# The start of a fused audio kernel: one item's scale factors raised and spread ahead of its block, fewer unread products, large constants loaded behind x

## The chip, the cores and the metric

One core of a Trainium2 chip runs the whole program in one launch. The metric is the device time of one launch in microseconds, the median of three runs. The engines are named as in the profile: PE (TensorE, with PEld its weight loads), DVE (VectorE), ACT (ScalarE), POOL (GpSimd) and SP (the queue that issues most transfers). A q behind a name (SPq, ACTq) is that engine's sequencer issuing something.

## What is computed

The input x is 16 items x 32 channels x 750 steps. Three layers follow one another, the last two added to their input:

```python
h = _L0_tok_ref(x, ...)          # step differences, two exponential averages (forward, backward), 32 -> 128
h = h + _L0_attn_ref(_layernorm(h, axis=-1), ...)   # 8 heads, decayed causal scores without a softmax, silu gate
h = h + _L0_ffn_ref(_layernorm(h, axis=-1), ...)    # 8 experts, 1024 chosen rows each, gelu
```

The first `_layernorm` divides every step's 128 features by their deviation. Since h before it is a linear map of 32 smoothed channels, the kernel never writes those features for the norm. It works out each step's variance from the 32 channels, raises it to -0.5 (the reciprocal deviation), and scales the 32 channels by it before the projections.

## The kernel before, in words

There are two stages. Stage 1 (token layer and attention, up to the rows that the experts read) takes about the first half of the time, and stage 2 (choice of rows and experts) the rest. The change touches only the first 50 us of stage 1.

**Blocks and items.** The 16 items are held four to a block: 4 x 32 channels fill the 128 partitions. For a block, DVE makes differences (`smooth_diff`), a forward and a backward scan (`smooth_forward`, `smooth_backward`) and their sum (`smooth_sum`, into `smooth`). PE multiplies `smooth` by a 128 x 128 matrix (`norm_units`), DVE multiplies the product by `smooth` (`norm_products`, into `prod`), PE sums over the channels of each item (`variance_unit`), and DVE adds a constant (`variances`, into `var_tok`, 125 partitions x 6 chunks x 4 items). POOL raises `var_tok` to -0.5 in three pieces of 8 columns (`first_rstd`, into `rstd_tok`). DVE repeats each value 32 times (`spread_rstd`, into `rstd_wide`). PE transposes that, six 125 x 128 tiles (`spread_units`, units r0 and r1). DVE multiplies the transposed values by `smooth` (`norm_rows`, into `s_norm`), and ACT keeps the values themselves (`keep_rstd`, into `rstd_rows`), since the bias needs them as a row.

**Items.** SP then copies an item's 32 rows of `s_norm` and its row of `rstd_rows` into `e_in`, twice each, for partitions 0 and 64 (`load`; it copies the item's rows of `smooth` into `r_in` first). PE makes gates, queries, keys and values from `e_in` (`gate_units`, `feature_units`, `token_units`, `last_token_unit`), then scores, their product with the values, and the output (`scores`, `values`, `output_units`).

**What sets the order.** Every engine has its own program, written out in order. `unit_order` (line 70) gives PE's results to the four PSUM banks in turn, and `claim` makes PE wait until the result four places earlier was read. `all_steps` runs the steps from n = -1: step -1 prepares item 0 (its gates, features and first scores) and the norms of block 1, step 0 works on item 0 and prepares item 1, and so on.

**The start.** SP loads the first 559 columns of the constants, then the identity into `o_rhs`, then the other 3349 columns (1.67 MB), then two bias rows. ACT loads x in four pieces of 375 KB. PE waits for all of the constants in `projection_weights` (line 389), and POOL before `first_rstd`. Between the parts of block 0's norm, PE runs products that nobody reads (`keep_warm(n)`, line 394: n products of 128 x 512, two records each in the profile): 8 while POOL raises, 11 while `s_norm` and `e_in` are made, and in step -1 4 ahead of the value units and 4 ahead of the first scores, 27 in all.

```python
            norm_units(0)
            projection_weights()
            variance_unit(0)
            keep_warm(8)
            spread_units(0)
            keep_warm(11)
            pe.wait_ge(setup_act, 4)
```

Of the kernel before, what the change touches and what calls it, by code (L numbers as in the profile page):

```python
# [11 lines left out]
ALU = mybir.AluOpType  # L12
# [3 lines left out]
B, CH, T, D = 16, 32, 750, 128  # L16
# [53 lines left out]
def unit_order():  # L70

    order = [("n0", 0), ("n1", 0), ("w", 0), ("r0", 0), ("r1", 0)]
    for n in range(-1, B + 1):
# [5 lines left out]
        if own:  # L79
            order += [("a0", n)]  # L80
        if after:
            order += [("u0", n + 1), ("u1", n + 1)]
        if n in VARIANCE_AT:
# [91 lines left out]
def program(nc, x, w1, b1, w2, b2, consts, bias_row, out):  # L175
# [7 lines left out]
    with ExitStack() as ctx:  # L183
# [48 lines left out]
        rstd_tok = s1("rstd_tok", [C, NC, PER_BLOCK])  # L232
        rstd_wide = s1("rstd_wide", [C, NC, PER_BLOCK, CH])
        s_norm = [s1(f"s_norm{k}", [128, T]) for k in range(2)]
        rstd_rows = [s1(f"rstd_rows{k}", [128, T]) for k in range(2)]
# [36 lines left out]
        rstd1_done = sem("rstd1_done")  # L272
        rstd_spread = sem("rstd_spread")
        normed = sem("normed")
        e_loaded = [sem(f"e_loaded{k}") for k in range(PER_BLOCK)]
# [41 lines left out]
        def _(sp):  # L317

            sp.dma_start(cst[:, 0:FIRST], consts[:, 0:FIRST]).then_inc(embedding_in, 16)
            ident_at = CONSTS["ident"][0]  # L320
            sp.dma_start(o_rhs[:, 0:D], consts[:, ident_at:ident_at + D]).then_inc(embedding_in, 16)
            sp.dma_start(cst[:, FIRST:], consts[:, FIRST:]).then_inc(consts_in, 16)
            for at in (0, 64):
# [3 lines left out]
            def load(it):  # L327
# [8 lines left out]
                for at in (0, 64):  # L336
                    sp.dma_start(r_in[slot][at:at + CH, :], smooth[mine, j, :]).then_inc(r_loaded[slot], 16)
                sp.wait_ge(normed, 2 * j + 2)
                sp.wait_ge(read["r1"], j + 1)
                if j:  # L340
                    sp.wait_ge(filled["u2"], it - PER_BLOCK + 1)
                    sp.wait_ge(filled["g1"], it - PER_BLOCK + 1)
                for at in (0, 64):
                    sp.dma_start(e_in[slot][at:at + CH, :], s_norm[j % 2][mine, :]).then_inc(e_loaded[slot], 16)
                    sp.dma_start(e_in[slot][at + CH:at + CH + 1, :],
                                 rstd_rows[j % 2][lo:lo + 1, :]).then_inc(e_loaded[slot], 16)

# [19 lines left out]
        def _(pe):  # L367
# [178 lines left out]
            variance_unit(0)  # L546
            keep_warm(8)
            spread_units(0)
            keep_warm(11)
            pe.wait_ge(setup_act, 4)  # L550

            def step(n, own, after, before, last):
# [8 lines left out]
                if n < 0:  # L561
                    keep_warm(4)

# [12 lines left out]
                if n < 0:  # L576
                    keep_warm(4)

# [13 lines left out]
        def _(act):  # L592
# [85 lines left out]

            keep_rstd(0)

            def step(n, own, after, before, last):
                if own is not None:
                    copy_scores(own, 1)
                if after is not None:
                    gates(after)
                    features(after, 1)

                if own is not None:
# [20 lines left out]
        def _(pool):  # L709
# [21 lines left out]
            def first_rstd(j, pieces=range(3)):  # L731

                if 0 in pieces:
                    pool.wait_ge(read["w"], j + 1)
                    if j:
                        pool.wait_ge(rstd_spread, j)
                n = NC // 3
                for k in pieces:
                    pool.tensor_tensor(rstd_tok[:, k * n:(k + 1) * n, :].rearrange("p c b -> p (c b)"),
                                       var_tok[:, k * n:(k + 1) * n, :].rearrange("p c b -> p (c b)"),  # L740
                                       const("half", C)[:, 0:n * PER_BLOCK], ALU.pow).then_inc(rstd1_done, 1)
# [41 lines left out]
        def _(dve):  # L783
# [46 lines left out]
            def spread_rstd(j):  # L830
                dve.wait_ge(rstd1_done, 3 * (1 + j))
                if j:
# [3 lines left out]
                                .broadcast_to([C, NC * PER_BLOCK, CH])).then_inc(rstd_spread, 1)  # L836

            def norm_rows(j):
                if j >= 2:
                    for k in range(PER_BLOCK):  # L840
                        dve.wait_ge(e_loaded[k], (j - 1) * 64)
# [86 lines left out]
            variances(0)  # L928
            smooth_backward(1)
            smooth_sum(1)  # L930
            spread_rstd(0)
# [695 lines left out]
```

## Time and profile before

| what | value |
|---|---|
| time, median of 3 runs | 617.19 us (617.14 to 628.96) |
| the profiled execution: its own time | 622.11 us |
| its span (first to last instruction) | 620.3 us |
| busy: PE, PEld, DVE, ACT, POOL | 83%, 58%, 61%, 47%, 57% |
| granted TensorE clock, mean | 0.913 |

The span is the time from the first to the last instruction of the one profiled execution, and its own time is 1.8 us more. In the profile's pages a timeline row gives the start, the duration (of the whole group, where several instructions are merged, xN), the engine, the line, and what is written from what. In brackets stands the idle time before it and what ended it. A name ending in a digit has lost its digit there (`e_in` for `e_in0`).

### The profile page before, as it was taken

Reading aid. Unit: us, or ns where it says so; the run is one execution under the profiler, and the core shown is the slowest. Engines: PE = TensorE matmul, PEld = TensorE weight load, DVE = VectorE, ACT = ScalarE, POOL = GpSimd, SP = SyncE. Lnnn points to the kernel's source line nnn. Section 1 sums busy time; section 2 is a strip of 40 time slices with the busy share of each in tenths; the row PEclk is TensorE's granted clock in tenths of the full one; section 3 lists DMA queues with packets and bytes.
Section 4 is the critical chain, followed back from the end, with each engine's and each line's share of the span. In section 5 each row is a group of like instructions: output and inputs, shape, how many; then the busy total and the mean of one; then the engine's idle time right before and its main releaser. Section 6 shows DMA issues by size and latency. Waiting matters only on the chain. (4 is left out here: it accounts for less than half of the span.)

```text
span 620.3 us, 15127 instructions
## 1 busy us (share of the span) xinstructions
PE 518.0 (83%) x6275; PEld 357.9 (58%) x6275; DVE 377.9 (61%) x830; ACT 290.6 (47%) x621; POOL 353.9 (57%) x242
## 2 busy tenths in 40 slices
PE   5999999999999999999629885496978778787880
PEld 2546676777677767776526554355556465554560
DVE  5305449666876666666637888778755858564200
ACT  1125565556555656666214551146455453464630
POOL 9414675558665966666400000746777777777764
PEclk9999999989999999999958996579889797897995
DMA  6030011322233223331241000114253443434332
GB/s 245 0 85 6 4 39 50 87 67 72 64 85 79 70 75 86 81 80 54 78 118 54 2 0 2 38 38 61 48 75 65 63 79 50 70 65 63 40 29 22
DMA packets 45144, 37.05 MB, mean 60 GB/s; under 512 B 5842, under 2 KB 39186, under 8 KB 44948
## 3 DMA queue, kind: packets, MB, share of 16 engines
q1 hardware_dynamic: 33236, 25.82, 15.6%
q0 software_dynamic: 11264, 8.72, 10.5%
q10 hardware_dynamic: 576, 1.54, 0.6%
q8 instruction: 50, 0.82, 0.6%
q14 instruction: 18, 0.15, 0.1%
HBM read 12.86 MB, written 16.96 MB: 48 GB/s over the span
## 5 line engine op out<-in xcount | busy, mean ns | idle before, releaser
L728 POOL TENSOR_TENSOR prob<-prob,cst 125x1000 f32<-125x1000 f32 x48 | 106.1, 2210 | 94.8 <-ACT prob L631 94.8
L1379 POOL DMA_INDIRECT out<-y,idx_add x64 | 100.2, 1565 | 40.8 <-DVE y L1588 26.1
L1359 POOL DMA_INDIRECT taken<-rows_dram,idx x64 | 65.1, 1018 | 96.3 <-DVE idx L1543 77.1
L1235 PE MATMUL bank<-takenT,w_sb 128*128 128x512 f32 x128 | 74.8, 715 | 7.9 <-ACT hidden L1330 5.8
L1530 DVE TENSOR_TENSOR slot_hot<-numbers,bank 125x4096 bf16<-125x4096 bf16 x18 | 79.0, 4414 | 0.0
L631 ACT COPY prob<-ps_score 125x1000 f32<-125x1000 f32 x48 | 47.6, 992 | 51.5 <-PE ps_score L422 51.5
L1247 PE MATMUL bank<-w_sb,hidden 128*128 128x128 f32 x512 | 61.4, 278 | 8.6 <-ACT hidden L1330 8.6
L1247 PEld LDWEIGHTS bank<-w_sb,hidden 128*128 128x128 f32 x512 | 58.4, 192 | 17.4 <-ACT hidden L1330 16.9
L1330 ACT ACTIVATE hidden<-bank,b_sb 128x512 f32<-128x512 f32 x64 | 43.1, 686 | 43.7 <-PE bank L1235 42.7
L852 DVE TENSOR_TENSOR prob<-ps_score,cst 125x1000 f32<-125x1000 f32 x48 | 56.9, 1185 | 9.3 <-PE ps_score L422 9.3
L422 PE MATMUL ps_score<-q_pair,k_feat 32*125 32x250 f32 x768 | 55.7, 404 | 0.0
L1584 DVE TENSOR_TENSOR y_sum<-bank,b_sb 128x512 f32<-128x512 f32 x16 | 11.0, 690 | 71.8 <-PE bank L1247 71.6
L1208 PE MATMUL bank<-block_val,slot_hot 125*128 125x16 bf16 x768 | 28.3, 179 | 31.2 <-DVE slot_hot L1530 31.2
L448 PE MATMUL bank<-prob,v_split 125*32 125x125 f32 x1536 | 52.7, 278 | 0.0
L1235 PEld LDWEIGHTS bank<-takenT,w_sb 128*128 128x128 f32 x128 | 25.5, 223 | 45.8 <-ACT hidden L1330 29.6
L1208 PEld LDWEIGHTS bank<-block_val,slot_hot 125*128 125x128 bf16 x768 | 27.4, 118 | 32.2 <-DVE slot_hot L1530 24.4
L448 PEld LDWEIGHTS bank<-prob,v_split 125*32 125x32 f32 x1536 | 39.6, 111 | 8.3 <-issue 8.1
L865 DVE TENSOR_TENSOR attn<-bank,gate 128x250 f32<-128x250 f32 x48 | 19.9, 414 | 36.7 <-PE bank L448 36.7
L422 PEld LDWEIGHTS ps_score<-q_pair,k_feat 32*125 32x125 f32 x768 | 35.0, 186 | 11.7 <-issue 10.5
L888 DVE TENSOR_TENSOR k_tok<-bank,cst 125x256 f32<-125x256 f32 x48 | 18.7, 418 | 36.2 <-PE bank L491 36.2
L1299 ACT ACTIVATE takenN<-taken 128x128 f32<-128x128 f32 x64 | 26.3, 485 | 22.0 <-DMA taken<-rows_dram,idx 22.0
L491 PE MATMUL bank<-w_raw,e_in 34*125 34x256 f32 x192 | 36.2, 402 | 0.0
(179 smaller groups left out, 932.5 us busy)
## 6 DMA issues: line engine op xcount, KB each, us to landing
rows_dram<-row_sb SPq DMA_DIRECT2D x16, 404.3 KB
out<-row_sb SPq DMA_DIRECT2D x16, 375.0 KB
w_sb<-in_L_ffn_W SPq DMA_DIRECT2D x16, 256.0 KB, 2.8
r_in<-smooth SPq DMA_DIRECT2D x32, 93.8 KB, 3.5
e_in<-s_norm SPq DMA_DIRECT2D x32, 93.8 KB, 2.1
cst<-in_consts SPq DMA_DIRECT2D x1, 1674.5 KB
xin<-in_x ACTq DMA_DIRECT2D x4, 375.0 KB, 7.7
taken<-rows_dram,idx POOLq DMA_INDIRECT x64, 2.6
```

The lines of the kernel that those rows point to most:

```text
L422: m = pe.matmul(ps_score[0:C, g, t * 2 * C:(t + 1) * 2 * C], k_feat[it % 2][rows, mine], q_pair[it % 2][rows, :, mine], start=True, stop=T ...
L448: m = pe.matmul(out[rows, t * C:(t + 1) * C], v_split[it % 2][:, first_of(b) + t, e * D + 32 * g:e * D + 32 * g + 32], prob[no % 2][:, g, ...
L631: act.copy(prob[no % 2][:, 2:4, :, :, :].rearrange("p g t e i -> p g (t e i)"), ps_score[0:C, 2:4, 0:BATCH * 2 * C]).then_inc(high_copied, 1)
L728: pool.tensor_tensor(high, high, const("mask", C).rearrange("p (g i) -> p g i", g=4)[:, 2:4, :].unsqueeze(2) .broadcast_to([C, 2, BATCH, 2 ...
L852: dve.tensor_tensor(prob[no % 2][:, 0:2, :, :, :].rearrange("p g t e i -> p g t (e i)"), ps_score[0:C, 0:2, 0:BATCH * 2 * C].rearrange("p ...
L1208: m = pe.matmul(ps_idx[:, 0:2 * G], slot_hot[it.slot][:, t // RUN, :, t % RUN], block_val[it.slot][:, t // RUN, :, t % RUN], start=(t == 0 ...
L1235: pe.matmul(ps_H[u % 2][:, :], w1_sb[it.slot][:, f * 128:(f + 1) * 128], takenT[:, k * 512:(k + 1) * 512], start=True, stop=True).then_inc ...
L1247: m = pe.matmul(ps_Y[k][:, g * D:(g + 1) * D], hidden[:, f, (4 * k + g) * 128:(4 * k + g + 1) * 128], w2_sb[it.slot][:, f, :], start=(f == ...
L1330: act.activation(hidden[:, f, k * 512:(k + 1) * 512], ps_H[u % 2][:, :], ACT.Gelu, bias=b1_sb[it.slot][:, f:f + 1]).then_inc(hidden_done, 1)
L1359: pool.indirect_dma_start(out=taken[it.slot][:, g, :], out_offset=None, in_=rows_dram[:, :], in_offset=bass.IndirectOffsetOnAxis(ap=idx[it ...
L1379: pool.indirect_dma_start(out=out_rows[:, :], out_offset=bass.IndirectOffsetOnAxis(ap=idx_add[it.slot][:, g:g + 1], axis=0), in_=y[it.slot ...
L1530: dve.tensor_tensor(slot_hot[it.slot][:, runs, :, :], slot_nos.broadcast_to([C, n, 128, RUN]), slots[:, runs].broadcast_to([C, n, 128, RUN ...
```

## The change

1. `unit_order` gives the transposes r0 and r1 of block 0 their banks after g0, g1, q1, k1 of item 0. On PE `spread_units(0)` moves into step -1, behind the gates and half of the features of item 0.
2. POOL raises block 0's values by item and no longer by chunk: item 0 alone (6 columns), item 1 alone (6), items 2 and 3 (12).
3. A short way for item 0: DVE repeats its values 32 times (`first_rows`, into `rstd_first`, 125 x 192), PE transposes six 125 x 32 tiles into `ps_score`, DVE multiplies by `smooth` on 32 partitions, ACT copies one partition into `rstd_rows[1]`, and SP's first load reads these. `first_rows` stands on DVE ahead of `smooth_sum(1)`. The whole block is spread and normed afterwards as before, for items 1 to 3.
4. The unread products are 2 + 5 ahead of step -1 and 2 within it: 9 where there were 27.
5. SP waits for the first piece of x before it issues the large constants.

```diff
-    order = [("n0", 0), ("n1", 0), ("w", 0), ("r0", 0), ("r1", 0)]
+    order = [("n0", 0), ("n1", 0), ("w", 0)]
...
         if after:
+            if n < 0:
+                order += [("r0", 0), ("r1", 0)]
             order += [("u0", n + 1), ("u1", n + 1)]
...
+            sp.wait_ge(x_in[0], 16)
             sp.dma_start(cst[:, FIRST:], consts[:, FIRST:]).then_inc(consts_in, 16)
...
-                sp.wait_ge(normed, 2 * j + 2)
-                sp.wait_ge(read["r1"], j + 1)
+                if it:
+                    sp.wait_ge(normed, 2 * j + 2)
+                    sp.wait_ge(read["r1"], j + 1)
+                else:
+                    sp.wait_ge(first_normed, 2)
+                    sp.wait_ge(first_kept, 2)
+                source = j % 2 if it else 1
...
-            keep_warm(8)
-            spread_units(0)
-            keep_warm(11)
+            keep_warm(2)
             pe.wait_ge(setup_act, 4)
+            pe.wait_ge(first_spread, 1)
+            for k in range(2):
+                for c in range(HALF):
+                    m = pe.transpose(ps_score[0:CH, k, chunk(c)], rstd_first[:, k * HALF + c, :], ident[0:C, 0:C])
+                m.then_inc(first_turned, 1)
+            keep_warm(5)
...
                 if n < 0:
-                    keep_warm(4)
+                    spread_units(0)
...
                 if n < 0:
-                    keep_warm(4)
+                    keep_warm(2)
...
-            keep_rstd(0)
+            for k in range(2):
+                act.wait_ge(first_normed, k + 1)
+                act.copy(rstd_rows[1][0:1, half_of(k)], ps_score[0:1, k, 0:HALF * C]).then_inc(first_kept, 1)
...
                     gates(after)
                     features(after, 1)
+                if n < 0:
+                    keep_rstd(0)
...
+                if j == 0:
+                    for lo, hi in ((0, 1), (1, 2), (2, PER_BLOCK)):
+                        pool.tensor_tensor(rstd_tok[:, :, lo:hi], var_tok[:, :, lo:hi],
+                                           const("half", C)[:, 0:NC * (hi - lo)].rearrange("p (c b) -> p c b", c=NC),
+                                           ALU.pow).then_inc(rstd1_done, 1)
+                    return
...
+            def first_rows():
+                dve.wait_ge(rstd1_done, 1)
+                dve.tensor_copy(rstd_first[:, :, :], rstd_tok[:, :, 0:1].broadcast_to([C, NC, CH])).then_inc(first_spread, 1)
+                for k in range(2):
+                    dve.wait_ge(first_turned, k + 1)
+                    dve.tensor_tensor(s_norm[1][0:CH, half_of(k)], ps_score[0:CH, k, 0:HALF * C],
+                                      smooth[0:CH, 0, half_of(k)], ALU.mult).then_inc(first_normed, 1)
...
             def norm_rows(j):
+                if j == 1:
+                    dve.wait_ge(e_loaded[0], 64)
...
             smooth_backward(1)
+            first_rows()
             smooth_sum(1)
```

How PE's instructions stand in a row between the end of `variance_unit(0)` and the first gates, with the semaphores that each waits for. Before (L397 unread products, L477 the block's transposes, L499 gates):

```order
L397 MATMUL ps_score<-cst 128x512 x8
L477 MATMUL bank<-cst,rstd_wide 128x125 [waits rstd_spread]
L477 MATMUL bank<-cst,rstd_wide 128x125 x2
L477 MATMUL bank<-cst,rstd_wide 128x125 [waits read_n0]
L477 MATMUL bank<-cst,rstd_wide 128x125 x2
L397 MATMUL ps_score<-cst 128x512 x11
L499 MATMUL bank<-e_in,w_raw 128x375 [waits read_n1,e_loaded0,setup_act]
```

And now (L410 unread products, L565 item 0's own transposes, L512 gates):

```order
L410 MATMUL ps_score<-cst 128x512 x2
L565 MATMUL ps_score<-cst,rstd_first 32x125 [waits first_spread,setup_act]
L565 MATMUL ps_score<-cst,rstd_first 32x125 x5
L410 MATMUL ps_score<-cst 128x512 x5
L512 MATMUL bank<-e_in,w_raw 128x375 [waits e_loaded0]
```

The block's transposes are gone from here, item 0's stand in their place with 2 unread products ahead of them and 5 behind, where there were 8 and 11.

PE in step -1, from the second gate instruction to the first scores. Before (L486 features, L491 values, L422 scores):

```order
L499 MATMUL bank<-e_in,w_raw 128x375 [waits read_w]
L486 MATMUL bank<-e_in,w_raw 128x375 [waits read_r0]
L486 MATMUL bank<-e_in,w_raw 128x375 [waits read_r1]
L397 MATMUL ps_score<-cst 128x512 x4
L491 MATMUL bank<-w_raw,e_in 125x256 [waits read_g1,read_g0]
L491 MATMUL bank<-w_raw,e_in 125x256 x3
L486 MATMUL bank<-e_in,w_raw 128x375 [waits read_q1]
L486 MATMUL bank<-e_in,w_raw 128x375 [waits read_k1]
L397 MATMUL ps_score<-cst 128x512 x4
L422 MATMUL ps_score<-q_pair,k_feat 125x250 [waits read_k1]
```

And now (L499 features, L490 the block's transposes, L504 values, L435 scores):

```order
L512 MATMUL bank<-e_in,w_raw 128x375 [waits read_n0]
L499 MATMUL bank<-e_in,w_raw 128x375 [waits read_n1]
L499 MATMUL bank<-e_in,w_raw 128x375 [waits read_w]
L490 MATMUL bank<-cst,rstd_wide 128x125 [waits read_g0,rstd_spread]
L490 MATMUL bank<-cst,rstd_wide 128x125 x2
L490 MATMUL bank<-cst,rstd_wide 128x125 [waits read_g1]
L490 MATMUL bank<-cst,rstd_wide 128x125 x2
L504 MATMUL bank<-w_raw,e_in 125x256 [waits read_k1,read_q1]
L504 MATMUL bank<-w_raw,e_in 125x256 x3
L499 MATMUL bank<-e_in,w_raw 128x375 [waits read_r0]
L499 MATMUL bank<-e_in,w_raw 128x375 [waits read_r1]
L410 MATMUL ps_score<-cst 128x512 x2
```

The block's transposes took the place of 4 unread products; the value units wait for the readers of the features in place of those of the gates, and the features behind them for the readers of the transposes.

On DVE, before, from the constant added to the variances to the first value unit:

```order
L826 TENSOR_SCALAR var_tok<-bank,b_eps 125x24 [waits filled_w]
L803 SCALAR_TENSOR_TENSOR bwd<-keep,last_diff,diff 128x750 [waits diff_done]
L809 TENSOR_TENSOR smooth<-fwd,bwd 128x750 [waits bwd_done,fwd_done]
L834 COPY rstd_wide<-rstd_tok 125x768 [waits rstd1_done]
L844 TENSOR_TENSOR s_norm<-bank,smooth 128x375 [waits filled_r0]
```

And now:

```order
L853 TENSOR_SCALAR var_tok<-bank,b_eps 125x24 [waits filled_w]
L830 SCALAR_TENSOR_TENSOR bwd<-keep,last_diff,diff 128x750 [waits diff_done]
L867 COPY rstd_first<-rstd_tok 125x192 [waits rstd1_done]
L870 TENSOR_TENSOR s_norm<-ps_score,smooth 32x375 [waits first_turned] x2
L836 TENSOR_TENSOR smooth<-fwd,bwd 128x750 [waits bwd_done,fwd_done]
L861 COPY rstd_wide<-rstd_tok 125x768 [waits rstd1_done]
L881 TENSOR_TENSOR s_norm<-bank,smooth 128x375 [waits filled_r0]
```

Three instructions for item 0 stand ahead of the sum of block 1 and of the block's own spread.

## Rows read from the trace of the kernel before

**Rows 1.** The page: busy time by engine, granted clock in tenths (40 slices).

```profile
PE 518.0 (83%) x6275; PEld 357.9 (58%) x6275; DVE 377.9 (61%) x830; ACT 290.6 (47%) x621; POOL 353.9 (57%) x242
PEclk9999999989999999999958996579889797897995
```

**Rows 2.** Timeline, 0 to 16 us: start, duration, engine, line, what from what.

```profile
4.90 0.94 DVE L792 TENSOR_TENSOR diff<-xin 128x749 f32<-128x749 f32 x1 [3.24 <-DMA xin<-in_x]
11.06 2.87 PE L460 MATMUL bank<-smooth,a_blk 128*128 128x375 f32 x4 [1.41 <-ACT b_eps L605]
13.85 1.92 PE L391 MATMUL ps_score<-cst,wec_d 128*33 128x512 f32 x4
```

**Rows 3.** Busy time by stretch, 3 to 12 us; last three columns: clock, DMA share, GB/s.

```profile
3.00:5.00 2.00, 0.00 (x0) 0.00 (x0) 0.10 (x1) 1.26 (x1) 1.83 (x4) 1.00 1.04 384
11.00:12.00 1.00, 0.94 (x2) 0.66 (x3) 0.43 (x1) 0.41 (x3) 0.94 (x2) 1.00 0.19 72
```

**Rows 4.** Timeline, 18 to 33 us.

```profile
18.25 9.89 PE L397 MATMUL ps_score<-cst 128*128 128x512 f32 x16
18.43 0.24 DVE L826 TENSOR_SCALAR var_tok<-bank,b_eps 125x24 f32<-125x24 f32 x1 [2.17 <-PE bank L468]
18.82 6.21 POOL L739 TENSOR_TENSOR rstd_tok<-var_tok,cst 125x8 f32<-125x8 f32 x3 [2.98 <-DVE var_tok L826]
23.51 0.34 PEld L397 LDWEIGHTS ps_score<-cst 128*128 128x128 f32 x1 [0.52 <-issue]
24.11 0.19 PEld L397 LDWEIGHTS ps_score<-cst 128*128 128x128 f32 x1 [0.26 <-issue]
25.07 0.56 DVE L834 COPY rstd_wide<-rstd_tok 125x768 f32<-125x768 f32 x1 [3.67 <-POOL rstd_tok L739]
27.97 0.80 PE L477 MATMUL bank<-cst,rstd_wide 125*128 125x125 f32 x6
28.49 1.00 DVE L844 TENSOR_TENSOR s_norm<-bank,smooth 128x375 f32<-128x375 f32 x2 [2.87 <-PE bank L477]
29.08 0.93 ACT L672 COPY rstd_rows<-bank 128x375 f32<-128x375 f32 x2 [12.08 <-DVE s_norm L844]
30.08 0.51 SPq L344 DMA_DIRECT2D e_in<-s_norm  x1
32.14 0.81 SPq L345 DMA_DIRECT2D e_in<-rstd_rows  x1
```

**Rows 5.** The line and operation of POOL's power, and its second use (6 columns).

```profile
L739 POOL TENSOR_TENSOR rstd_tok<-var_tok,cst x12: 1624/1628/2997, 18.8 to 215.1; 125x8 f32<-125x8 f32 x12
L747 POOL TENSOR_TENSOR row_sb<-moments,cst 125x6 f32<-125x6 f32 x16 | 21.2, 1325 | 8.7 <-DVE moments L908 7.8
```

**Rows 6.** The tile e_in on SP, 30 to 33.1 us: its transfers' landing.

```profile
DMA to landing us min/median/max: 1.9/2.0/2.1
```

**Rows 7.** Timeline, 38 to 55 us: step -1 and the start of step 0.

```profile
38.16 0.90 PE L499 MATMUL bank<-e_in,w_raw 34*128 34x375 f32 x4
41.09 0.51 ACT L624 COPY k_feat<-bank 128x375 f32<-128x375 f32 x1
43.25 1.13 PE L491 MATMUL bank<-w_raw,e_in 34*125 34x256 f32 x8
44.22 0.80 PE L486 MATMUL bank<-e_in,w_raw 34*128 34x375 f32 x4
48.58 1.13 PE L422 MATMUL ps_score<-q_pair,k_feat 32*125 32x250 f32 x16
53.70 0.90 PE L499 MATMUL bank<-e_in,w_raw 34*128 34x375 f32 x4
```

**Rows 8.** Timeline of PE and granted clock by stretch, 61 to 68 us.

```profile
61.50 1.89 PE L448 MATMUL bank<-prob,v_split 125*32 125x125 f32 x32
66.72 1.07 PE L448 MATMUL bank<-prob,v_split 125*32 125x125 f32 x32
62.00:64.00 2.00, 2.00 (x36) 1.51 (x32) 0.42 (x1) 0.76 (x3) 0.54 (x1) 0.50 0.03 8
```

More of the change, by code:

```diff
@@ L233, in program @@
         rstd_wide = s1("rstd_wide", [C, NC, PER_BLOCK, CH])
+        rstd_first = s1("rstd_first", [C, NC, CH])
         s_norm = [s1(f"s_norm{k}", [128, T]) for k in range(2)]
@@ L273, in program @@
         rstd_spread = sem("rstd_spread")
+        first_spread = sem("first_spread")
+        first_turned = sem("first_turned")
+        first_normed = sem("first_normed")
+        first_kept = sem("first_kept")
         normed = sem("normed")
@@ L343, in load @@
                 for at in (0, 64):
-                    sp.dma_start(e_in[slot][at:at + CH, :], s_norm[j % 2][mine, :]).then_inc(e_loaded[slot], 16)
+                    sp.dma_start(e_in[slot][at:at + CH, :], s_norm[source][mine, :]).then_inc(e_loaded[slot], 16)
                     sp.dma_start(e_in[slot][at + CH:at + CH + 1, :],
-                                 rstd_rows[j % 2][lo:lo + 1, :]).then_inc(e_loaded[slot], 16)
+                                 rstd_rows[source][lo:lo + 1, :]).then_inc(e_loaded[slot], 16)
             load(0)
```

## The prediction

> **What bounds the kernel now.** I read the page first. PE is busy 83% of the span [rows 1], and no other engine is near it, so in the long run the time is the length of PE's own program. The change does nothing to that program after step -1. Its question is only when step 0 may begin. So I read the timeline of the first 55 us, and looked on PE for what the real products wait for.
>
> It shows one chain. The first piece of x has landed at 4.90, and the products of `norm_units` begin at 11.06 [rows 2]. `var_tok` is there at 18.43 + 0.24 = 18.67, POOL raises from 18.82 to 25.03, DVE has spread by 25.07 + 0.56 = 25.63, but PE begins the transposes only at 27.97, because 8 unread products stand ahead of them in its program until then [rows 4]. DVE's `s_norm` is done at 29.49, ACT's rows at 30.01, and SP issues four transfers from 30.08, the last at 32.14 [rows 4]. That one lands 2.0 to 2.1 later [rows 6], at 34.2. The gates begin at 38.16 [rows 7]: 11 unread products hold PE for 4.0 us more than the data needs. In step -1 the gates to the first scores take 48.58 - 38.16 = 10.42 us [rows 7], of which 8 unread products are by far the most. So 6 us of the start are PE's own filling, and the rest is the chain through POOL, DVE, ACT and SP.
>
> The filling is not all waste. A weight load of these products takes 0.34 us at 23.51 and 0.19 at 24.11, and the 16 records take 9.89 us in all [rows 4]: seven of 0.86 (18.2 to 24.2) and nine of 0.43 make 9.9. The granted clock reads 1.00 in every stretch here [rows 3], so that column does not tell this step; the durations do: one of PE's two levels, 1.2 GHz, before about 24.1, and the other, 2.4 GHz, after. PE had then run unread products without a break since 18.25, for 5.9 us.
>
> **Part by part.** The profiled execution took 622.11 us (span 620.3), 4.9 above the median of 617.19. I make the sum within the span and take it off both.
>
> *A, up to the gates of item 0.* `var_tok` at 18.67 as before. POOL's first power took 3.00 us, the others 1.62 each for 8 columns, so its first use is dearer by 1.37; 6 columns cost 1.33 elsewhere [rows 5]. Item 0's piece: 1.33 + 1.37 = 2.70, at most 3.0, so it is done at 21.5. DVE's scan of block 1, begun right behind `var_tok`, is over by then. The copy of 192 columns is not in the trace; 768 took 0.56 and 24 took 0.24 [rows 4], so 0.3: 21.85. PE's 2 unread products (four records of 0.86) run to 21.6, so PE is waiting. Six transposes took 0.80 at the upper level [rows 4]; I take 1.6 at the lower, with first results 0.8 after their start (0.52 at the upper). DVE's halves of 0.50 then end at 23.2 and 24.0, as the columns are as many as before on fewer partitions, and ACT's of 0.47 at 24.5. SP issues from 24.55, and by the same spacing (32.14 + 2.1 - 30.08 = 4.2) the last transfer lands at 28.7. From 23.4 PE also has 5 unread products, ten records: 4.3 us at the upper level, to 27.7, or 8.6 at the lower, to 32.0, and 0.5 to hand over. So the gates begin between 28.7 (the transfer decides) and 32.5 (the products do, all slow). If the rise comes again 5.9 us after dense work begins (23.4), it comes at 29.3: seven records of 0.86 and three of 0.43 end at 30.7, gates at 31.2. The 2 products ahead may count for something, so I take 30.6. **A: 30.6 - 38.16 = -7.6, ends -9.5 and -5.7.**
>
> The Trainium skill, "TensorE: Matmul & The Clock Gate", section "Part 1: The HAM clock gate", says that the slow level is the default, that sustained work lifts it, and that the moment moves from run to run; by it the rise could as well come earlier, and A would be up to 1.9 larger.
>
> *B, gates to first scores.* Let the gates begin at S. In the trace gates and features end at S + 1.53, and ACT has read the last feature at 41.60 = S + 3.44 [rows 7]. Before, four unread products covered this wait. Now the block's transposes fill 0.8 of it, with DVE's `s_norm` (1.0) and ACT's rows (0.93) behind. The values wait for that same read: S + 3.5, and the features behind them end 1.77 later (45.02 - 43.25 [rows 7]), S + 5.3; their own wait, ACT's rows at S + 3.44 + 0.93 = S + 4.4, is over. Two unread products, 1.7 + 0.2 to hand over: scores at S + 7.1 against S + 10.42. **B: -3.3.** POOL's three pieces together cost about 6.3, as before (the columns are 24 either way), so the block's own spread is ready at 25.7, long before S + 1.8. ACT's table load for the gates falls into the wait for the transfer, as before.
>
> *C, what less filling costs.* With 2.8 us of light work and waiting in step -1 the lower level may return. The trace has such a fall: between 62 and 64 the granted clock is 0.50, and the 32 products of `values` take 1.89 there and 1.07 at 66.72 [rows 8]; PE had sent small tiles and waited before it. The dip costs 0.8 there and, by the same ratio, as much again on the 1.1 us of products next to them: 1.5 or so. In step -1 the work from the values to the scores is 3.6 us, so a fall costs 0 to 3.1. The nearest row is the dip: **C: +1.5, ends 0 and +3.1.**
>
> *D, the constants behind x.* The transfers run at full share from 3 to 5 and at 0.19 from 11 to 12 [rows 3], so all of the start's 3.5 MB is there at about 11.2, the large constants among it. But they stand behind 0.34 MB on SP's queue, about as much as x's first piece, so x meets the same traffic until it has nearly landed. I take -0.1, ends -0.4 and 0. The price: 1.67 MB now start after 4.9 + 0.4. At 384 GB/s [rows 3] that is 4.4 us, behind the rest of x until about 7, so they land near 11.5 in place of 11.2, and PE wants them at 13.85 [rows 2]. SP's next work, item 0's `r_in`, waits for `smooth` anyway. Cost 0.
>
> The Trainium skill, "DMA: Bandwidth & Descriptors", section "Queues, rings and completion order", says that each transfer engine takes turns between the queues that have work; by that, holding one back would hand x up to its turn. The 384 GB/s of rows 3 while x lands fit a shared medium, and the sum would be 0.3 better.
>
> *Moved waits.* Item 1's `e_in` now waits for the block's rows, S + 4.4 = 35.0, and lands 4.2 later at 39.2. Its gates come 15.5 after S before [rows 7] and 12.2 now: 42.8. Slack 3.6, so 0. Items 2 and 3 need as much of SP each (four transfers issued in 3 us [rows 4], and `r_in`), while their gates come about 15 apart. `smooth_sum(1)` moves to about 24 and is first read after the first scores, near 38: 0.
>
> **Sum:** -7.6 - 3.3 + 1.5 - 0.1 = -9.5 us. The span becomes 610.8, the profiled execution 612.6, the median 607.7, which is 1.5% less. A measurement of this kernel can tell about 2% (12.3 us) from no change.
>
> **Rivals.**
> 1. *The level rises early and holds.* Then the transfer decides: A -9.5, B -3.3, C 0, D -0.4: -13.2, 604.0. For it: the rise at 24.1 would only have to stay where it is. Against it: the transposes and a wait of 0.3 now stand just ahead of that moment. Chance 0.15.
> 2. *The held constants are late.* If they land past 13.85, every us beyond it is added. 2.5 late beyond that, for two queues draining worse than in rows 3, gives 610.2. Against it: 2.3 us of slack. Chance 0.06.
> 3. *PE stays at the lower level (slower than before).* Place: from the gates on into items 0 and 1. Products of the same kind take 1.89 / 1.07 = 1.77 as long there; with all that is not PE's, about 1.7. The saving without C is 11.0, so it decides from 11.0 / 0.7 = 16 us at that level. At 25 us: +17.5 - 11.0, 623.7. For it: 18 of 27 fillers are gone. Against it: the trace's dips are followed by full level within about 4 us [rows 8]. Chance 0.05.
> 4. *The change does not do what it says:* the start is shorter, but a later wait on a fixed time takes it back. It would give 615 to 617. Against it: from step 0 on nothing waits for a transfer older than one step. Chance 0.04.
>
> **How the numbers follow.** The forecast has 0.70. Its own ends, 30.6 replaced by 32.5 and C by 3.1, give -5.9, 611.3; the first rival gives 604.0. I widen both a little for what three runs leave open: 603.3 to 612.3. Faster by over 2% means under 604.85: nearly all of rival 1, 0.14. Slower by over 2% means over 629.5, only the worst of rival 3: 0.02. Within 2%: 0.84.
>
> **What the profile after would show.** A right: first piece of POOL near 2.7 us, `s_norm` for item 0 by 24.0, last `e_in` by 28.7, gates near 30.6, with unread products right up to them. If instead the gates wait for the transfer, it is rival 1. B right: scores 7.1 after the gates. C: the weight loads of the last 2 unread products 0.86 apart (fallen) or 0.43 (held). D: first difference at 4.8 to 4.9, and no wait on PE at the projections near 13.85. The forecast is wrong if the gates begin outside 28.5 to 32.5, if item 1's gates wait for `e_in`, or if the steps after 0 are longer than before.

## The result and the profile after

The changed kernel takes 615.61 us in the median of 20 runs (609.64 to 621.7), the kernel before 622.54 us in 20 runs (617.11 to 628.96). The ratio is 0.9888 with a 95% interval of 0.9855 to 0.9921: 1.1% faster. That is within the 2% that were called no change, but clear of noise. The forecast was 607.7 us. The three runs of before that it started from had a median of 617.19; twenty have 622.54. The medians are of all runs, while the ratios leave out the runs that are more than 1.5% above the fastest of the same kernel.

The profiled execution took 617.47 us (span 615.5) where before's took 622.11 (620.3), so 4.8 us of span are gone. The page of the changed kernel:

```profile
span 615.5 us, 15074 instructions
PE 511.8 (83%) x6245; PEld 361.1 (59%) x6245; DVE 379.1 (62%) x833; ACT 291.7 (47%) x623; POOL 354.1 (58%) x242
PEclk9988999899999999999755795589889798897995
```

PE's share is what it was [rows 1]. The clock row has changed in the middle: behind the unbroken 9s of stage 1, before has 58996579 and after has 755795589. There is less clock in the slices from about 292 to 354 us, far from anything that the change touches.

The timeline of the start, PE's real products and what they wait for:

```profile
5.09 0.94 DVE L819 TENSOR_TENSOR diff<-xin 128x749 f32<-128x749 f32 x1 [3.43 <-DMA xin<-in_x]
14.05 1.80 PE L404 MATMUL ps_score<-cst,wec_d 128*33 128x512 f32 x4
17.11 1.96 PE L410 MATMUL ps_score<-cst 128*128 128x512 f32 x4
17.29 0.24 DVE L853 TENSOR_SCALAR var_tok<-bank,b_eps 125x24 f32<-125x24 f32 x1 [0.84 <-PE bank L481]
20.41 0.26 DVE L867 COPY rstd_first<-rstd_tok 125x192 f32<-125x192 f32 x1 [1.19 <-POOL rstd_tok L761]
20.82 0.80 PE L565 MATMUL ps_score<-cst,rstd_first 125*32 125x125 f32 x6 [1.74 <-DVE rstd_first L867]
21.46 4.46 PE L410 MATMUL ps_score<-cst 128*128 128x512 f32 x10
22.90 0.51 SPq L357 DMA_DIRECT2D e_in<-s_norm  x1
26.95 0.90 PE L512 MATMUL bank<-e_in,w_raw 34*128 34x375 f32 x4 [1.03 <-DMA e_in<-rstd_rows]
30.55 2.07 PE L504 MATMUL bank<-w_raw,e_in 34*125 34x256 f32 x8 [1.21 <-ACT k_feat L641]
33.80 3.10 PE L410 MATMUL ps_score<-cst 128*128 128x512 f32 x4
36.83 1.13 PE L435 MATMUL ps_score<-q_pair,k_feat 32*125 32x250 f32 x16
41.95 0.90 PE L512 MATMUL bank<-e_in,w_raw 34*128 34x375 f32 x4
```

Read it from the brackets. Unread products no longer lead up to the gates: PE waits for the last piece of `e_in`, and the gates begin at 26.95, where they began at 38.16 [rows 7]. The first scores come at 36.83 instead of 48.58, 11.75 us earlier. The four records at 17.11 take 0.49 each and not 0.86 [rows 4]: PE was at its upper level before 17 us in this execution, and at 24.1 in before's.

From there to the end of stage 1 the distance stays: PE's products for item 0's states lie 11.7 us ahead of before's, those for item 15's 11.85, and the thresholds of stage 2's search begin 11.79 us ahead. Then 7 us go again, in the 16 rounds of the search. One engine, one line, before (L1409) and after (L1447):

```profile
324.21 0.22 DVE L1409 SCALAR_TENSOR_TENSOR thresholds<-cst,width,low 128x3 f32<-128x3 f32 x1
328.13 0.22 DVE L1409 SCALAR_TENSOR_TENSOR thresholds<-cst,width,low 128x3 f32<-128x3 f32 x1
331.87 0.22 DVE L1409 SCALAR_TENSOR_TENSOR thresholds<-cst,width,low 128x3 f32<-128x3 f32 x1
334.78 0.22 DVE L1409 SCALAR_TENSOR_TENSOR thresholds<-cst,width,low 128x3 f32<-128x3 f32 x1
```

```profile
312.42 0.22 DVE L1447 SCALAR_TENSOR_TENSOR thresholds<-cst,width,low 128x3 f32<-128x3 f32 x1
316.34 0.22 DVE L1447 SCALAR_TENSOR_TENSOR thresholds<-cst,width,low 128x3 f32<-128x3 f32 x1
320.26 0.22 DVE L1447 SCALAR_TENSOR_TENSOR thresholds<-cst,width,low 128x3 f32<-128x3 f32 x1
324.18 0.22 DVE L1447 SCALAR_TENSOR_TENSOR thresholds<-cst,width,low 128x3 f32<-128x3 f32 x1
```

A round takes 3.92 us or 2.91. In before two are long (3.92 and 3.74), in after nine are, the last of them 3.74. Busy time and clock by stretch, changed kernel, first round and first short one (third column from the right is the granted clock):

```profile
312.40:316.30 3.90, 3.64 (x13) 3.13 (x12) 2.68 (x13) 1.67 (x5) 0.00 (x0) 0.50 0.79 187
347.50:350.40 2.90, 2.49 (x13) 1.64 (x12) 2.56 (x11) 1.50 (x4) 0.00 (x0) 1.00 0.00 0
```

A long round is one at a granted clock of 0.50, that is 1.2 GHz. The chain of work that ended last shows what it consists of (start, length, what; x is the number of instructions):

```profile
317.20 1.91 PE bank L1185 x4
319.33 0.43 PE bank L1197 x2
319.76 1.06 PE bank L1185 x2
```

L1185 is this stage's own filling, 2 unread products ahead of a round's sums and 1 behind, which were to keep the clock up; L1197 is the last of the sums. At the lower level the filling lasts longer than the counting it hides behind (DVE's count is complete at 318.25, PE is free at 319.12), and the sums wait for it. So the profiled 4.8 us are 11.8 saved in the start less 7.0 in the search. Was the second the change's doing?

### The profile page after: what moved, and what is told of

It is laid out like the page before. It is cut to its first block, busy times and chain, and to the rows that moved or that the text cites. A ratio compares the mean times of both kernels' runs of the same rounds, so it can differ in the third digit from the quotient of the medians.

```text
span 615.5 us, 15074 instructions
## 1 busy us (share of the span) xinstructions
PE 511.8 (83%) x6245; PEld 361.1 (59%) x6245; DVE 379.1 (62%) x833; ACT 291.7 (47%) x623; POOL 354.1 (58%) x242
## 3 DMA queue, kind: packets, MB, share of 16 engines
q1 hardware_dynamic: 33236, 25.82, 15.8%
## 4 chain that ended last, share of the span: by engine, by line
PE 30%; DVE 11%; ACT 6%; issue 2%; POOL 1%; ACTq 0%; DVEq 0%
PE bank L1285 10%; PE bank L1273 10%; DVE slot_hot L1568 6%; PE bank L1185 4%; ACT hidden L1368 3%; ACT L1368 2%; PE bank L1246 2%; ACT scratch_act L1318 1%; POOL out L1417 1%; PE bank L1197 1%; DVE y_sum L1622 1%; DVE y L1626 1%; PE bank L1194 1%; PE bank L1229 1%; ACT scratch_act_part L1320 1%
## 5 line engine op out<-in xcount | busy, mean ns | idle before, releaser
L435 PE MATMUL ps_score<-q_pair,k_feat 32*125 32x250 f32 x768 | 55.7, 404 | 0.0
L435 PEld LDWEIGHTS ps_score<-q_pair,k_feat 32*125 32x125 f32 x768 | 35.0, 186 | 11.8 <-issue 10.5
L1185 PE MATMUL bank<-cst 128*128 128x256 f32 x96 | 41.3, 555 | 0.0
L504 PE MATMUL bank<-w_raw,e_in 34*125 34x256 f32 x192 | 37.2, 413 | 1.2 <-ACT k_feat L641 1.2
```

The lines of the kernel that those rows point to most:

```text
L435: m = pe.matmul(ps_score[0:C, g, t * 2 * C:(t + 1) * 2 * C], k_feat[it % 2][rows, mine], q_pair[it % 2][rows, :, mine], start=True, stop=T ...
L1185: pe.matmul(banks[7][:, 0:256], const("centre"), const("projections")[:, 0:256], start=True, stop=True)
```

## The experiments

Two theories and a question. **L** says that the number of long rounds is chance, the same for both kernels, and that the start saves 7 to 12 us in every run. **R** says that the shorter start puts the rounds at the lower level. The question is which part of the change saves what. Twelve runs followed, of eight edited kernels and the changed one; each run has a name, such as fill_only. Each execution also has its mean granted clock, and in the seven profiles without added filling between the stages this goes with the rounds: 0.905 to 0.913 with two or three long rounds, 0.884 to 0.890 with seven to nine.

**The changed kernel again** (after_again and after_third, no edit).

> The changed kernel unaltered, to see what differs from one execution to the next. Theory L (the clock's level in the 16 search rounds of stage 2 is chance): the first scores are again near 36.8 us, every later event of stage 1 keeps its distance to them, and the number of slow rounds (3.92 us against 2.91) is another than the 9 of the first profile; each one fewer takes 1.0 us off. Theory R (the shorter start itself puts the rounds at the lower level): again about 9 slow rounds, and the time again near 617. Against the kernel before, both say 6 to 8 us less.

> The changed kernel unaltered a third time, for the share of runs with few slow search rounds (mean granted clock 0.900 or more): 24 of 57 runs of the kernel before, 12 of 26 of the changed one so far. Theory L: about half again, and a time of 609 to 618 us, each class 7 to 8 us below the same class of the kernel before. Theory R (the change puts the rounds at the lower level): nearly none.

Measured: 612.48 us (6 runs; ratio 0.9857, 0.9799 to 0.9916) and 613.71 us (12 runs; 0.9891, 0.9842 to 0.9941). The first scores came at 37.49 and 36.82, and long rounds were three and two instead of nine, spans 610.9 and 608.8. Over all runs of which the clock is known, both classes counted: 35 of 74 of the kernel before are at 0.900 or more, mean 619.1 us, the other 39 have a mean of 625.9. Of the changed kernel 18 of 38 are, mean 611.0, and the other 20 have 617.6. The shares are the same (47% each), and each class is 8.1 to 8.3 us faster in the mean; with only those runs that the ratios count, the second class is 6.8 us faster (623.6 and 616.8). R is out: two more executions of the same kernel had two and three long rounds where the first had nine.

The upper class of the kernel before is itself of two kinds: 21 of its 35 runs are at 0.915 with a mean of 617.1 us, and 13 at 0.913 with 622.3. The profiled execution, 622.11 us at 0.913, is of the second kind. The changed kernel's 18 have no such second group. They are 6.1 us below the first kind and 11.3 below the second, which agrees with the spans of before and after_third, both with two long rounds: 620.3 - 608.8 = 11.5. So the saving is 6 or 11 us, where L had said 7 to 12. What tells the two kinds apart comes below, under the search.

**Fewer fillers alone (fill_only), early rows with more filling (fill_back).**

```diff
-            keep_warm(8)
+            keep_warm(5)
             spread_units(0)
-            keep_warm(11)
+            keep_warm(5)
```

with 1 and 2 in place of 4 and 4 in step -1, in the kernel before.

> The kernel before with fewer unread products alone: 5, 5, 1 and 2 in place of 8, 11, 4 and 4. If most of the saving is PE's filling, the gates of item 0 follow their transfer near 31 (38.16 before, 26.95 after the whole change) and the first scores come near 38 to 39 (48.58 before, 36.83 after): 9 to 10 of the 11.75 us. If the early rows of item 0 carry the saving, fewer than 4 us. Time against before: 6 to 10 us less if the rounds of the search come out alike.

In the changed kernel, fill_back. It is not the early rows alone: 17 unread products stand in it, 2, 11, 0 and 4, where the kernel before has 27.

```diff
-            keep_warm(5)
+            keep_warm(11)
...
-                    keep_warm(2)
+                    keep_warm(4)
```

> The changed kernel with 11 and 4 unread products where it has 5 and 2. PE begins them near 21.5 and they last 9.4 us at the upper level, so the gates come near 31.4 in place of 26.95, and the scores 6.2 us later than after the change, near 43. So the early rows alone, without the cut filling behind them, give about 5 of the 11.75 us.

Measured: fill_only 616.78 us (ratio 0.9903, 0.9865 to 0.9941), gates at 30.86, scores at 40.28. fill_back 618.87 us (0.9953, 0.991 to 0.9997), scores at 45.25. PE in fill_only:

```profile
24.64 0.86 PE L477 MATMUL bank<-cst,rstd_wide 125*128 125x125 f32 x6 [2.90 <-DVE rstd_wide L834]
25.34 4.46 PE L397 MATMUL ps_score<-cst 128*128 128x512 f32 x10
30.86 0.90 PE L499 MATMUL bank<-e_in,w_raw 34*128 34x375 f32 x4 [1.06 <-issue]
```

Set against the profiled 48.58, four numbers edited give 8.3 of 11.75 us. But the level rose early here (the ten records at 17.20 take 4.54) and late there, and before_warm below, the early case of the kernel before, has its scores at 45.04. Like with like, the filling gives 4.8 us (45.04 to 40.28) and the early rows on top of it 3.5 (to 36.82). fill_back, where the level rose late, keeps 3.3 us of the late case (48.58 to 45.25). The gates come another 3.9 us forward with the early rows (30.86 to 26.95). With 11 products behind the early rows they stand at 32.99, against 28.78 with 5 (after_warm_2 below, also a late rise): 4.2 us of the early rows' worth are hidden by filling. Both expectations were too good: the scores of fill_only came 1.3 us later than the 39 expected and saved 8.3 us instead of 9 to 10, and those of fill_back came at 45.25 instead of near 43. The early rows without any cut in the filling were not run.

**The constants issued at once** (const_early, the changed kernel without `sp.wait_ge(x_in[0], 16)`).

> The changed kernel with the large constants issued at once, not behind x. The first difference of x begins within 0.2 us of 5.0, and everything after it too: no change in time that can be measured (under 0.3 us). A rival, that holding the constants back gives x a faster way, would show a later first difference by 0.5 us or more.

The first difference begins at 5.17 (5.09 and 5.12 with the wait, 4.90 before). So holding the constants back does not bring x sooner. The time, 617.56 us, is above the changed kernel's, with all ten runs in the lower class. With steady rounds, below, the difference is gone.

**The search entered at the upper level.** In the changed kernel PE idles 12.6 us between stage 1's last product and stage 2's first, and enters the search at 0.50:

```profile
307.24 1.48 PE L1170 MATMUL bank<-cst,logits 125*128 125x125 f32 x6 [12.60 <-PEq L1022]
300.00:304.00 4.00, 0.00 (x0) 0.00 (x0) 0.00 (x0) 0.20 (x1) 0.00 (x0) 0.50 0.35 98
```

Into this gap:

```diff
             all_steps(step)
+            keep_warm(14)
...
+            keep_warm(6)
             pe.wait_ge(edges_set, 3)
...
+            keep_warm(1)
             pe.wait_ge(ends_done, 2)
```

in the changed kernel (after_warm), in the kernel before (before_warm), and in the one with early constants (const_early_warm). The first 14 are of 128x512, the 6 and the 1 of 128x256.

> The changed kernel with unread products where PE idles between the stages: 14 of 128x512 behind stage 1's last values, 6 and 1 of 128x256 between the first operations of stage 2. Theory L (the search rounds are slow because PE enters them at its lower level after 12 us of idling, and comes out of it at a chance moment): all 16 rounds take 2.91 us, the search 46.6 us where it took 56.5, 50.4 and 49.5, and the time is 2.8 to 10 us below the changed kernel's, near 606 to 608, with nearly all its spread gone. If instead the level falls whatever PE did before, rounds of 3.92 remain and the time stays near 612 to 617.

> The same products in the kernel before. Search 46.6 us, time 612 to 618. The difference to the changed kernel with them is then the start alone: theory L says 7 us where the level in the start rises early in both, 11 to 12 us where it rises late in the kernel before, so 9 to 10 in the median. If the start's saving were lost again by something that the change itself does, it would be 7 us or less, as in the first comparison.

> The changed kernel with those products and the large constants issued at once. Its ten runs without them all lay at 615 us or above. Theory L: that was chance of the rounds, and with the rounds steady it lies within 1 us of the changed kernel with the same products. A rival, that holding the constants back is worth something in itself: 2 us or more slower than it.

Measured: after_warm 609.4 us (0.9819 of the kernel before, 0.9763 to 0.9875), before_warm 615.95 (0.9918, 0.9875 to 0.9961), const_early_warm 609.31. All rounds in the three profiles are short, 47.7 us for the search instead of 49.4 to 56.6 (46.6 expected). The time and its spread missed the expectation a little: 606 to 608 us with nearly no spread were expected of after_warm, and its six runs lie from 607.5 to 613.7, those of its repetition below from 604.9 to 615.2. PE in after_warm, and clock by stretch:

```profile
294.27 12.19 PE L410 MATMUL ps_score<-cst 128*128 128x512 f32 x28
307.12 0.83 PE L1171 MATMUL bank<-cst,logits 125*128 125x125 f32 x6 [0.66 <-PEq L1023]
307.79 2.76 PE L1178 MATMUL bank<-cst 128*128 128x256 f32 x12
```

```profile
300.00:320.00 20.00, 17.63 (x73) 10.61 (x72) 11.20 (x41) 5.51 (x15) 0.00 (x0) 1.00 0.46 124
```

Without work between the stages the granted clock falls to 0.50 there, and with it it stays at 1.00. The pair differs by 6.6 us in the median, and by 6.9 in the profiles (search begins at 319.0 and 312.1). I had expected 9 to 10 of theory L and had given "7 or less" to a loss that the change itself causes. The profiles decide between the two: in before_warm the level rose early, as in after_warm, and that alone makes the kernel before faster. Its gates come at 34.62 in place of 38.16, and item 1's states 14.0 us behind item 0's in place of 15.6, 5.1 us in all. That is also what lies between the two kinds of upper-class runs of the kernel before (617.1 and 622.3): they are most likely the early and the late rise. The gates are 7.8 us apart in the pair (34.62 and 26.80), item 0's states 6.8 and the search 6.9, so nothing is lost behind item 0. What is lost ahead of it is the lower level in step -1, which in after_warm reaches into the first scores (2.03 us for 1.13). That nine of before_warm's twelve runs lay within 2 us of each other, at 615.2 to 616.9, while the kernel before without the filling was often of the later kind, I can't explain. const_early_warm equals after_warm, so part 5 of the change is worth nothing that these runs can tell, and that const_early was in the lower class ten times of ten (and fill_only nine times of twelve) stays without a cause.

**The waits of the start filled** (tight, and again as tight_again). On top of after_warm:

```diff
-            keep_warm(2)
+            keep_warm(3)
...
-            keep_warm(5)
+            keep_warm(6)
...
                     spread_units(0)
+                    keep_warm(1)
```

and, in tight_early, six products of 128x128 ahead of `norm_units(0)` as well.

> The changed kernel with the products between the stages, and three more in the start, each in a wait of PE: 3 in place of 2 ahead of the first item's transposes, 6 in place of 5 behind them, and 1 behind the block's transposes in step -1. If PE's lower level in step -1 comes from its waits there (1.9 us for the transfer, 1.2 us for ACT's reading), gates to scores take 7.1 us in place of 9.9 to 10.6 and the time falls by 2.5 to 3.5 us against the changed kernel with steady rounds. If the level falls there whatever fills the waits, or the products only delay what is behind them, the time is the same or up to 1 us more.

> As the one before, with 6 unread products of 128x128 in PE's wait for x's sum (9.9 to 11.2 us). If the early or late rise in the start depends on what PE did there, the variances come at 17.1 or earlier in the profile and the runs lie closer together; if it is chance, nothing changes beyond 0.5 us.

> The changed kernel with the products between the stages, again and on this chip, to compare the two others with: 607 to 610 us, search 47.7 us, gates to scores 9.9 to 10.6 us.

> The changed kernel with products between the stages and three more in the start, again, beside the changed kernel on one chip: 604 to 609 us in nearly all runs, 5 to 8 us below the changed kernel's median, gates to scores 7.2 us.

Measured: tight 606.72 us (0.9784, 0.9735 to 0.9833) and again 606.87 (0.9794, 0.9737 to 0.985), tight_early 606.13 (0.9776, 0.9717 to 0.9835), after_warm_2 609.09 (0.9794, 0.9733 to 0.9854). PE in step -1 of tight:

```profile
27.25 0.90 PE L512 MATMUL bank<-e_in,w_raw 34*128 34x375 f32 x4 [0.18 <-DMA e_in<-rstd_rows]
29.48 1.03 PE L410 MATMUL ps_score<-cst 128*128 128x512 f32 x2
30.85 1.13 PE L504 MATMUL bank<-w_raw,e_in 34*125 34x256 f32 x8 [0.34 <-ACT k_feat L643]
32.54 1.99 PE L410 MATMUL ps_score<-cst 128*128 128x512 f32 x4
34.45 1.13 PE L435 MATMUL ps_score<-q_pair,k_feat 32*125 32x250 f32 x16
```

The values take 1.13 us (2.07 in the changed kernel), the two products 1.99 (3.10), and gates to scores 7.20 (7.21 in tight_again) against 9.88, 10.12 and 9.87 in the three profiles of the changed kernel. So three products in three waits, 1.7 us for DVE's copy, 1.0 for the transfer and 1.2 for ACT's reading, spare 2.7 us of lower level. They went in together, so which of them holds the level is not shown. The median falls by 2.4 us, from six runs each that overlap (after_warm_2 604.9 to 615.2, tight 606.5 to 608.5). Against the changed kernel on the same chip, tight_again is 6.8 us faster (606.87 and 613.71), and 11 of tight's 12 runs lie at 605.0 to 608.5. So tight is faster than both kernels; the profiles give 2.7 of the 6.8 us to the start, and the rest goes with the filling between the stages.

tight_early rises early in its profile (variances at 16.34, the first gates at 26.0, scores at 33.21), but shows that the filling between the stages is no guarantee:

```profile
307.00:310.00 3.00, 2.49 (x12) 1.64 (x12) 2.72 (x14) 1.51 (x5) 0.00 (x0) 0.93 0.99 192
310.00:313.90 3.90, 3.90 (x13) 3.13 (x12) 2.54 (x12) 1.50 (x4) 0.00 (x0) 0.50 0.42 138
```

Its first round ran at the upper level and the second at the lower, as did the next seven (the last of them in part), and two of its six runs had a mean clock of 0.905 and took 611.0 and 611.5 us. One of tight_again's had 0.898 and took 616.0. So the level can fall in the rounds although PE enters them at the upper one. That the runs would lie closer together did not come true (604.3 to 611.5). Six runs don't settle whether tight_early beats tight.

## Why the prediction was off

**The step that failed** is the last one of the sum: "I make the sum within the span and take it off both". The sum, -9.5 us, was read from a profiled execution of 622.11 us and taken off a median of 617.19, as if the same saving lay in both. It does not. The profiled execution is of the kind in which the level rises late, and 617.19 is by its time of the other: there the kernel before needs 5.1 us less itself (in before_warm gates 3.5 us sooner and 1.6 less in item 1). Measured in the upper class, the change saves 11.3 us of the first and 6.1 of the second. From 617.1 that leads to 611.0, not to 607.7. The other 4.6 us up to the median of 615.61 come with the long rounds: half of the runs of either kernel have about seven more of them, at 1.0 us each. Put the other way, the median of three was 5.4 us below that of twenty, and the medians of twenty differ by 6.9 us instead of 9.5.

Neither effect had a term. Rival 4 was put aside because "from step 0 on nothing waits for a transfer older than one step", which looks only for waits on fixed times. The clock row of before already had 0.5 and 0.6 between 300 and 400 us [rows 1], and I did not ask what a round costs at either level, nor why the profiled execution stood 4.9 us above the median. The two long rounds in before's trace would have given the first. They make a spread of 7 us, which three runs can't average out. The range, 603.3 to 612.3, was built from the start's terms only. Its width would have held the effect; it did not hold the place.

**The profile's own sum.** The forecast for the profiled execution was -9.5 us, and its span became 4.8 less. The search took 7.05 us more, and the start had saved 11.85 by item 15's states, 2.4 more than the sum. The forecast's own sign of being wrong, gates outside 28.5 to 32.5, was there too: 26.95.

**The terms with the level rising early in both** (before_warm and after_third): A -7.7, B -3.2, C +2.7, which is the -8.2 between their first scores (45.04 and 36.82). So C was the term of the start that was mis-sized. A further 1.6 us go in item 1 (states 15.65 us behind item 0's in after_third, 14.0 in before_warm; in after the clock is at 0.50 once more from 50 to 52 us), and 6.6 are left, near the 6.1 of the runs.

**A, up to the gates: -7.6 forecast.** -11.2 in the first pair of profiles. Of that, 3.5 is the level rising late in before's and early in after's. In a pair in which both rise early (before_warm 34.62, after_third 26.95) it is -7.7. Where it rises late in both (38.16, and after_warm_2's 28.78) it is -9.4. The parts were close: POOL's first piece 2.69 (2.70 forecast), DVE's copy 0.26 (0.3), four transfers landing 4.1 us after the first issue (4.2). What failed in A is the choice of 30.6: I let five products decide, most of them at the lower level. In none of the profiles of the changed kernel did they; the transfer did, and the late case came to 28.78, the 28.7 that I had named as its bound. In after_warm_2 the rise came just before them:

```profile
18.46 3.76 PE L410 MATMUL ps_score<-cst 128*128 128x512 f32 x4
22.17 1.41 PE L565 MATMUL ps_score<-cst,rstd_first 125*32 125x125 f32 x6
23.37 4.51 PE L410 MATMUL ps_score<-cst 128*128 128x512 f32 x10
28.78 0.90 PE L512 MATMUL bank<-e_in,w_raw 34*128 34x375 f32 x4 [0.91 <-DMA e_in<-rstd_rows]
```

The rise came between 23.2 and 23.9 here, at 24.1 in before. I had put it 5.9 us behind 23.4, because PE had run unread products since 18.25 in before. But PE had been busy without a break since 11.06 there, and since 11.27 here, so the 5.9 us were no reason. The Trainium skill, "TensorE: Matmul & The Clock Gate", section "Part 1: The HAM clock gate", has the moment vary by about 0.5 us from run to run. It varies here too, but by some 8 us, and the measurement decides: the variance products take 1.47 us in after, 1.74 in after_again and 2.68 in after_warm_2, so the rise lay before 15.8, shortly after 15.9 and near 23.5 in executions of the same products.

**B, gates to scores: -3.3 forecast.** It held: 7.20 us in tight, where the level stays up, against 10.42 before, so -3.2.

**C, the dip in step -1: +1.5 forecast.** The mechanism was there in all seven profiles with the changed kernel's start, the size was not: gates to scores took 8.85 to 10.56 us, 1.7 to 3.4 above tight's. 2.7 us is the median, near the upper end of 3.1 that I had named. The 1.5 came from a dip at 61 to 66 us with no filling in it [rows 8]; here two unread products stand between the values and the scores, and they take 3.10 us instead of 1.99.

**D, the constants: -0.1 forecast.** x was not earlier but 0.2 later in the profile, with and without the wait, so this is scatter. The constants were there in time: the projections began at 14.05, 2.80 us behind the first norm product as before (2.79). The trace names the bias rows behind the constants as what came last. The transfers still ran a little between 12 and 13 us (DMA share 0.04) and not at all from 13 to 14, so at least 1 us of slack was left of the 2.3 that I gave.

```profile
14.04 0.19 PEld L404 LDWEIGHTS ps_score<-cst,wec_d 128*33 128x33 f32 x4 [1.05 <-DMA w_raw<-in_bias_row]
12.00:13.00 1.00, 1.00 (x3) 0.67 (x2) 0.00 (x0) 0.00 (x0) 0.94 (x2) 1.00 0.04 18
13.00:14.00 1.00, 1.00 (x2) 0.00 (x0) 0.61 (x1) 0.00 (x0) 0.94 (x2) 1.00 0.00 0
```

**The rivals.** Rival 1 came true in its first half: the level rose early, and the transfer decided. It did not hold through step -1. Rival 3 was near the truth in its mechanism, PE at the lower level for 35 us, but named the wrong place, and it is not the change that does it. Its price was also too high: a long round costs 1.0 us in 3.9, not 0.7 us for every us. Rival 2 did not occur. Rival 4 named 615 to 617 us, and 615.61 lies there by luck: no wait took the start back, since all of the first pair's 11.8 us are still there when the search begins.

## What to carry to other kernels

Unread products that keep the clock up are themselves work on the chain when it is down. Read in both states what a loop with fillers costs, and put them where the engine really waits: here three products in waits of 1.0 to 1.7 us gave 2.7 us back, and taking fillers out of places where real work was due gave 4.8. Before a few us are explained, look at how the mean clock of single runs groups, and compare within a group: here one pair of profiles showed 4.8 us saved, the start of that pair 12, and the groups 6 or 11 by where the level rose. A sum that is read from one profile can be taken only off runs of its own group. And early rows are worth less while filling stands between them and their use: 4.2 us less with 11 products than with 5.

## What was not expected of the hardware

At a granted clock of 0.50 a search round keeps PE busy without a gap (3.90 of 3.90 us), and yet nine in a row stayed there in one execution and two in another, with the same instructions. At 1.00 PE is busy 2.5 of 2.9 us in a round, and in 13 of 14 profiles no round fell back once it was there. Work in the 12.6 us between the stages moved the entry to the upper level in all seven profiles that had it, and a fall inside the rounds came in one of the seven. Why the kernel with early constants had all of its ten runs in the lower class (0.870 to 0.895), where the changed kernel had 20 of 38, remains open.
